# Switch mixing in a twelve-layer model: products on two engines, sums by identity matmuls

## The diff under test

GpSimd forms two fifths of the products and VectorE three fifths. The reduce is gone: TensorE multiplies each slice of products by the identity and accumulates in PSUM, five matmuls of 512 columns a tile for the values and eight of 320 columns for the outputs, with two accumulators `total`. ScalarE copies the sum out. The loops are unrolled over the eight tiles.

```diff
@@ switch_head_layer: the two calls
-                         "p e h d -> p (h d) e", v)
+                         lambda p: [p[:, e, :, :] for e in range(E)], v)
...
-                             "p e h d -> p e d h", a)
+                             lambda p: [p[:, :, h, :] for h in range(H)], a)
@@ switch_mix_block
-        multiplied, summed = sem("multiplied"), sem("summed")
-        by_dve = sem("by_dve")
-        POOLS = E - 2
+        total = [ps(f"total{u}", [P, HALF]) for u in range(2)]
+        by_pool, by_dve = sem("by_pool"), sem("by_dve")
+        summed, taken = sem("summed"), sem("taken")
+        POOLS = 2
+
+        def products(eng, ops, n, chosen, done):
+            u = n % 2
+            if n >= 2:
+                eng.wait_ge(summed, n - 1)
+            hold_waits(eng, m)
+            for e in chosen:
+                last = ops.tensor_tensor(prod[:, u, e, :, :], left(n)[:, e], right(n)[:, e], ALU.mult)
+            last.then_inc(done, 1)
...
+                for n in range(TT):
+                    products(pool, nc.gpsimd, n, range(POOLS), by_pool)
...
+                for n in range(TT):
+                    products(dve, nc.vector, n, range(POOLS, E), by_dve)
...
-                        nc.vector.tensor_reduce(out, src, AX.X, ALU.add).then_inc(summed, 1)
...
+            @block.tensor
+            def _(pe):
+                for n in range(TT):
+                    u = n % 2
+                    pe.wait_ge(by_pool, n + 1)
+                    pe.wait_ge(by_dve, n + 1)
+                    if n >= 2:
+                        pe.wait_ge(taken, n - 1)
+                    parts = terms(prod[:, u, :, :, :])
+                    for x, part in enumerate(parts):
+                        out = total[u][:, 0:dst.shape[-1]].rearrange("p (a d) -> p a d", d=DH)
+                        last = nc.tensor.matmul(out, m.ident[:, :], part, start=(x == 0), stop=(x == len(parts) - 1))
+                    last.then_inc(summed, 1)
+
+            @block.scalar
+            def _(act):
+                for n in range(TT):
+                    act.wait_ge(summed, n + 1)
+                    nc.scalar.copy(dst[:, n, :], total[n % 2][:, 0:dst.shape[-1]]).then_inc(taken, 1)
```

More of the change, by code:

```diff
@@ L1828, in _, with switch_mix_block @@
                                         mask[:, :, :].rearrange("p (t g) e -> p t (g e)", t=TT)[:, :, 0:H * E], ALU.mult)
-def switch_mix_block(nc, m, H, DH, E, what, left, right, order, dst):
+def switch_mix_block(nc, m, H, DH, E, what, left, right, terms, dst):
     ctx, sb, ps, sem = scope(nc, m)
```

## What the kernel has to compute

```python
wv = _topk_mask(gl_v, SEL) * jax.nn.sigmoid(gl_v)
xv = jnp.einsum('btd,edk->btek', x, Wv)
v = jnp.einsum('bthe,btek->bhtk', wv, xv)            # mix of values: sum over the 5 experts
...                                                  # scores, softmax, attn
mask_o = _topk_mask(gl_o, SEL)
out = jnp.einsum('bthe,bthk,ekd->btd', mask_o, attn, Wo)   # mix of outputs: sum over the 8 heads
```

## The kernel as it stood

| | |
|---|---|
| time, median of 3 | 5164.43 us (5154.88 to 5165.85) |
| the profiled execution: its time | 5167.57 us |
| the profiled execution: its span | 5165.7 us |
| PE (TensorE) busy | 4392.9 us, 85% |
| PEld (weight loads) busy | 3382.8 us, 65% |
| DVE (VectorE) busy | 3138.3 us, 61% |
| ACT (ScalarE) busy | 2327.1 us, 45% |
| POOL (GpSimd) busy | 1068.7 us, 21% |

### Its profile

The page is one execution under the profiler, slowest core; times in us unless marked ns, Lnnn a source line. Parts: engine busy times, 40 slices in busy tenths (PEclk is TensorE's granted clock), DMA queues, the critical chain, the costliest instruction groups (busy, mean ns, idle before and its releaser), DMA issues. The chain is left out here.

```text
span 5165.7 us, 105091 instructions
## 1 busy us (share of the span) xinstructions
PE 4392.9 (85%) x41868; PEld 3382.8 (65%) x41868; DVE 3138.3 (61%) x5295; ACT 2327.1 (45%) x4138; POOL 1068.7 (21%) x811
## 2 busy tenths in 40 slices
PE   6999999999986347999977799999687899998667
PEld 4676767676764134888854688787476787876355
DVE  4777777777745574444342577776455677776733
ACT  2454545454533121444431466666233566664233
POOL 1344343443324230000030000000321000000022
PEclk9999999999998676999988799999888899999778
DMA  2111111111100002333200111110011111110285
GB/s 64 39 44 39 44 39 45 39 46 38 46 27 5 15 13 76 109 113 111 68 12 30 39 41 40 38 40 25 11 37 39 40 39 40 40 40 26 87 289 172
DMA packets 223149, 276.89 MB, mean 54 GB/s; under 512 B 34148, under 2 KB 192619, under 8 KB 221804
## 3 DMA queue, kind: packets, MB, share of 16 engines
q1 hardware_dynamic: 215820, 251.65, 16.2%
q0 software_dynamic: 6880, 18.85, 1.7%
HBM read 250.86 MB, written 29.88 MB: 54 GB/s over the span
## 5 line engine op out<-in xcount | busy, mean ns | idle before, releaser
L1250 DVE TENSOR_REDUCE b_max_parts<-b_maxima 128x4 f32<-128x1024 f32 (+1 forms) x448 | 497.9, 1111 | 260.4 <-PE b_maxima L1090 251.6
L534 POOL TENSOR_TENSOR b_e_sum<-b_e_sum,b_e 128x1024 f32<-128x1024 f32 (+1 forms) x176 | 422.8, 2402 | 741.3 <-ACT b_e L740 741.3
L839 DVE TENSOR_TENSOR b_eL<-b_e,b_eH 128x1024 fp32r<-128x1024 f32 (+1 forms) x208 | 444.6, 2137 | 120.8 <-ACT b_eH L743 119.3
L1220 ACT ACTIVATE b_e<-b_scores 128x1024 f32<-128x1024 f32 (+1 forms) x416 | 405.3, 1022 | 168.8 <-PE b_scores L1111 168.7
L740 ACT ACTIVATE b_e<-b_pair 128x1024 f32<-128x1024 f32 (+1 forms) x208 | 213.1, 1025 | 436.5 <-PE b_pair L603 436.5
L792 DVE TENSOR_REDUCE b_max_parts<-b_pair 128x1 f32<-128x1024 f32 (+1 forms) x256 | 252.2, 988 | 210.4 <-PE b_pair L577 210.3
L603 PE MATMUL b_pair<-b_qH,b_kHX 128*128 128x512 f32 (+1 forms) x832 | 346.4, 416 | 5.5 <-DVE b_qS L807 2.6
L1107 PE MATMUL b_scores<-b_q_of_pair,b_keys 32*128 32x128 f32 x6656 | 313.3, 300 | 9.6 <-ACT b_e L1220 8.1
L1107 PEld LDWEIGHTS b_scores<-b_q_of_pair,b_keys 32*128 32x128 f32 x6656 | 257.5, 182 | 53.3 <-issue 39.5
L1062 PE MATMUL b_kv<-b_cX,b_w_hi 128*128 128x256 f32 (+1 forms) x896 | 272.2, 314 | 21.1 <-DVE b_cX L1243 19.6
L1262 DVE TENSOR_TENSOR b_e_of_both<-b_e 128x1024 f32<-128x1024 f32 x192 | 235.3, 1225 | 86.1 <-ACT b_e L1220 78.4
(11 more groups left out here) (550 smaller groups left out, 11693.6 us busy)
## 6 DMA issues: line engine op xcount, KB each, us to landing
b_raw<-in_ctx_tiles_dram SPq DMA_DIRECT2D x192, 256.0 KB, 2.7
b_raw<-in_ctx_tiles_dram SPq DMA_DIRECT2D x208, 224.0 KB, 2.5
b_w<-in_l_experts_dram SPq DMA_DIRECT2D x64, 384.0 KB, 6.3
b_ctx_for_stats<-in_ctok_dram SPq DMA_DIRECT2D x96, 193.0 KB, 2.5
b_ctx_tok<-in_ctok_dram SPq DMA_DIRECT2D x96, 192.0 KB, 2.7
b_xT<-in_ctxT_dram SPq DMA_DIRECT2D x48, 256.0 KB
slots_x<-zero_rows SPq DMA_DIRECT2D x94, 128.0 KB, 1.8
b_x_in<-slots_x SPq DMA_DIRECT2D x94, 128.0 KB, 2.9
```

Source lines behind the costliest of these rows:

```text
L534: nc.gpsimd.tensor_tensor(es[0:KT[n], u, :], es[0:KT[n], u, :], e[0:KT[n], s, :], ALU.add).then_inc(es_added, 1)
L839: nc.vector.tensor_tensor(eL[r, s, :], e[r, s, :], eH[r, s, :].bitcast(F32), ALU.subtract).then_inc(eL_ready, 1)
L1220: nc.scalar.activation(e[0:n, s, o, :].rearrange("p (c r n) -> p r c n", c=KD, r=PAIRS), Q[0:n, :, o, :, :], ACT.Exp).then_inc(exp_done, 1)
L1250: nc.vector.tensor_reduce(mx[:, half * 4:half * 4 + 4, (v + ahead) % VISITS], M[:, :, :].rearrange("p x (y n) -> p (x y) n", y=2)[:, :, 0: ...
```

## Timing with the edit

The edit saved 0.5% of the run time.

| | before | after |
|---|---|---|
| time, median | 5164.43 us (5154.88 to 5165.85, 5 runs) | 5133.25 us (5129.62 to 5142.5, 5 runs) |
| span of the profiled execution | 5165.7 us | 5127.8 us |
| stage that mixes the values | 54.9 us | 41.1 us |
| self-attention between the two stages | 50.2 us | 50.2 us |
| stage that mixes the outputs | 54.8 us | 41.4 us |

The ratio after to before is 0.995, with a 95% interval of 0.9932 to 0.9967: faster by 17 to 35 us. A stage is counted from VectorE's first product to the end of its last reduce or copy. From the first product to the last transpose the kernel before took 1908.2 - 1742.6 = 165.6 us and the changed one 1878.5 - 1741.3 = 137.2 us, 28.4 us less.

The account below looks back on a forecast made before the run. VectorE was taken to bound both mixing stages before, and TensorE after the change. Savings of 14 + 13 + 2 = 29 us gave a forecast of 5136 us, with a range of 5121 to 5156.

Parts of the forecast that it names:

- transposes behind the second stage: After the second mixing stage: they start at full clock, which gives perhaps 2 us.
- a tile of matmuls: TensorE in either stage: 2,560 columns at 0.87 us per 512-column program matmul, about 4.34 us at full clock.
- TensorE's clock rise: In each stage: granted clock rises from 0.50 some 4 us in, costing 2 to 3 us a stage.
- The feared case: Both stages: clock stays 0.50, tile 8.7 us, stage some 73, end about 5201; slower by over 0.2% had chance 0.09.
- fill the pipeline: Start of the first stage: 2.8 us to fill, before 34.7 us of matmuls.
- VectorE's three products: Each tile of both stages: with the reduce removed, VectorE needs some 2.1 to 3 us.
- hid behind the reduce: Kernel before, each tile: GpSimd's three products, near 1.2 us each, hide behind VectorE's 4.5 us reduce.
- the second stage as a whole: Stage from 1847.7 us: 42 us in place of 54.8, a little more than the first for shorter matmuls.
- The terms: Savings of 14 us in the first stage, 13 in the second and 2 in the transposes, 29 us in sum.

## Review

### Why the prediction was right

The main cause of the measured gain is that the sum of the products left VectorE, where a reduce took 4.5 us of each tile's 6.6, for TensorE, which was idle and needs 4.29 us a tile. That shortened two stages that nothing overlaps, from 54.9 to 41.1 us and from 54.8 to 41.4 us: 27.2 us of a measured gain of 31.2 us in the medians (interval 17 to 35 us). The transposes behind the second stage gave 1.2 us more, and the 2.8 us that are left lie within the spread of the runs. With the loops unrolled and the products split anew, but the sums left on VectorE, the kernel took 5168.44 us against 5157.16 us before, so none of the gain is from there.

Point by point:

- The prediction priced a tile of matmuls at 4.34 us, from a 512-column projection of the same layer: the trace records 32 matmuls in 13.9 us for the program's 16. Measured: 4.29 us for five of 512 columns and 4.30 us for eight of 320. Counting records against the program's loop was the step that mattered; the mean of one record (0.59 us) would have mis-sized it.
- It had TensorE's clock rise some 4 us after its start and cost 2 to 3 us a stage. Measured: the first matmuls, from 1745.1 to about 1749 us, ran at a granted clock of 0.50 and the rest of the stage at 1.00. From the first matmul to the first copy passed 6.7 us in place of a tile's 4.29, so it cost 2.4 us. In the second stage the rise came about 5 us in, and the first tile took 7.1 us. The Trainium skill, "TensorE: Matmul & The Clock Gate", section "What's actually happening", has 1.2 GHz as the idle default and activity as what lifts it; these two stages agree. The feared case, the clock at 0.50 throughout, would have given 8.7 us a tile, and did not come.
- It gave 2.8 us to fill the pipeline. Measured: 3.8 us, from VectorE's first product at 1741.3 us to the first matmul at 1745.1.
- It let VectorE's three products take 2.1 to 3 us a tile. This step missed: they took 3.62 us. The prediction treated a product of 0.69 us, the median, as the usual one and 1.56 us as an exception. In the kernel before, the two products of a tile took 2.15 us in all tiles but the last, which is why its tiles took 6.6 us and not 2 x 0.69 + 4.5 = 5.9: a product issued while GpSimd worked on one took 1.55 us. So GpSimd's products, which the prediction hid behind the reduce, ran in part beside VectorE's and held them up. In the changed kernel two in three are of that sort. It cost nothing but part of the fill, because 3.62 is under 4.29.

  With all products on VectorE each took 0.69 us, five in a row 3.10 us, and the stages stayed at 40.7 and 41.3 us. With half of the matmuls left out as well, the first stage took 27.9 us on VectorE alone and 31.6 us on two engines, where the products are the bound; the second took 28.2 and 34.5 us, with part of the difference from a low clock of TensorE in the latter.

  The Trainium skill, "SBUF — State Buffer", section "Who interferes with whom", says that a VectorE instruction with both inputs in SBUF contends with a GpSimd instruction that reads SBUF, and calls this contention an exclusive lock. The trace agrees that each is held up, and nearly in turns: in streams of their own VectorE's products come one each (3.10 - 0.69)/4 = 0.60 us and GpSimd's one each 1.0 us (four of the kernel before, which start from 1745.6 to 1748.6 us with no product of VectorE beside them), so the five one after the other would take some 3 x 0.60 + 2 x 1.0 = 3.8 us, an estimate from these spacings, and they took 3.62.
- It gave about 2 us to the transposes behind the second stage, which now find the clock high. Measured: their median fell from 421 to 273 ns, and the time from the end of the stage to the last of them from 5.7 to 4.5 us, so it gave 1.2 us.
- The self-attention between the stages was left out of the sum. Measured: 50.2 us in both.

The terms sum to 28.4 us by the trace, where 29 was predicted. Part of that closeness is luck: the fill was put about 1 us too low in each stage and the transposes' gain 0.8 us too high, and the second stage as a whole 0.6 us too long. The profiled spans differ by 37.9 us; 8 us of that is a loop of the next layer, 530 us in one execution of the kernel before and 522 us in another, so it is not the change's. That kernel's spans were 5165.7 and 5138.0 us in two profiled executions; a difference of two profiles of this program is no measure of a change of 30 us, while the stages repeat to 0.1 us.

### What to carry to other kernels

Where a reduce on VectorE bounds a stage and TensorE is idle, sums by identity matmuls in PSUM are worth pricing: columns times the cost of one of the program's float32 matmuls, plus the time that TensorE's clock takes to rise. Before splitting elementwise work of two SBUF inputs between VectorE and GpSimd, price each beside the other and not alone: here VectorE alone did five products in 3.1 us and the two together in 3.6. Where a group's shortest and longest differ twofold, do not price by its median: look at what a whole tile took. For a small change in a long program, compare the stage and not the span.

### What the runs showed of the hardware

- A 128x512 float32 product of two SBUF inputs took 0.69 us on VectorE alone and 1.54 us when it was issued while one on GpSimd ran; GpSimd's took 1.05 us alone and 1.50 us beside VectorE's.
- VectorE's reduce of 128x2560 float32 and GpSimd's products hardly held each other up: in the kernel before, products that ran wholly beside a reduce took 1.06 us, and that reduce 4.52 us, against 4.47 us for the last one, which had none beside it.
- A float32 matmul of the program of 512 columns with 128 rows takes 2 x 0.43 us at full clock in a steady stream, and one of 320 columns over a strided view keeps the same rate: 4.30 against 4.29 us for 2,560 columns.
- TensorE's granted clock fell to 0.50 in the next layer while its records show it busy without a gap, for about 34 us in one execution of the kernel before and about 17 us in another. No run here shows why.
